# ScalarE's order of squares in an output projection, and four weight tiles in freed buffers

### Which function is being tuned?

```python
def _L0_attn_ref(x, Wqkv, bqkv, Wo, bo):
    ...
    out = jnp.einsum('bqk,bkd->bqd', attn, v)
    return jnp.einsum('bqd,dc->bqc', out, Wo) + bo
def _L0_ffn_ref(hidden_states, gate_w, up_w, down_w, fc1_w, fc2_w, expert_w, ln_gamma, ln_beta):
    ...
    h = jax.nn.relu(jnp.einsum('bsh,hi->bsi', hidden_states, up_w)) ** 2
    shared_out = jnp.einsum('bsi,ih->bsh', h, down_w)
    x_latent = jnp.einsum('bsh,hl->bsl', hidden_states, fc1_w)
    ...
    return _layernorm(shared_out + routed_out, ln_gamma, ln_beta)
x = x + _layernorm(_L0_attn_ref(_layernorm(x, axis=-1), ...), axis=-1)
x = x + _layernorm(_L0_ffn_ref(_layernorm(x, axis=-1), ...), axis=-1)
```

### Which lines change?

ScalarE's loop is split in two functions. The squares of y of chunk i no longer stand right behind its four writes of `ob`, but behind the squares and the square root of chunk i + 1. fc1 tiles 1 to 4 go to the buffers of Wo's first four tiles, each when the last chunk has used that tile; before, tiles 1 and 2 went to the buffer of `xs[0]` when chunk 6's y was stored and squared. The later tiles keep their five buffers, with numbers shifted by two.

```diff
 def ring_slot(n):
     if n == 0:
         return 0
-    if n < 3:
+    if n < 5:
         return 4 + n
-    return (n - 2) % 5
+    return (n - 4) % 5
...
-    wf += [at(f"wf{5 + s}", [128, 4096], BF16, (144 + 8 * s) * KB) for s in range(2)]
+    wf += [at(f"wf{5 + s}", [128, 4096], BF16, (112 + 8 * s) * KB) for s in range(4)]
...
             if n == 0:
                 g.wait_ge(o_mm, 32)
-            elif n < 3:
-                g.wait_ge(y_st[0], 64)
-                g.wait_ge(vy_sq, 28)
             elif n < 5:
+                g.wait_ge(o_mm, 56 + n)
+            elif n < 7:
                 g.wait_ge(o_ev, 64)
-            elif n == 5:
+            elif n == 7:
                 g.wait_ge(o_mm, 64)
-            elif n == 6:
+            elif n == 8:
                 g.wait_ge(ht_mm, 28)
...
-        for i in range(8):
+        def o_squares(i):
             for p in range(4):
                 s.wait_ge(o_ev, 8 * i + 2 * p + 2)
                 if p >= 2:
                     s.wait_ge(o_sq, 4 * i + p - 1)
-                elif i > 0:
-                    s.wait_ge(vy_sq, 4 * i + p - 1)
+                elif i > 1:
+                    s.wait_ge(vy_sq, 4 * i + p - 5)
                 s.activation(junk[p % 2][:], ob[i % 2][:, 1024 * p:1024 * p + 1024], AF.Square,
                              accum_out=so2[:, i, p:p + 1]).then_inc(o_sq, 1)
             s.wait_ge(o_var, i + 1)
             s.activation(c1[:, i, 5:6], c1[:, i, 4:5], AF.Sqrt, bias=epsc).then_inc(o_sd, 1)
+
+        def y_squares(i):
+            for p in range(4):
+                f = slice(1024 * p, 1024 * p + 1024)
+                if p >= 2 or i == 7:
+                    s.wait_ge(vy_sq, 4 * i + p - 1)
+                s.activation(junk[p % 2][:], xs[i % 2][:, f], AF.Square, bias=c1[:, i, 8:9],
+                             accum_out=vyq[:, i, p:p + 1]).then_inc(vy_sq, 1)
+
+        for i in range(8):
+            o_squares(i)
+            if i > 0:
+                y_squares(i - 1)
             s.wait_ge(h_bias, i + 1)
             for p in range(4):
                 f = slice(1024 * p, 1024 * p + 1024)
                 s.activation(ob[i % 2][:, f], xs[i % 2][:, f], AF.Identity,
                              bias=c1[:, i, 8:9]).then_inc(h_tok, 1)
...
+        y_squares(7)
```

More of the change, by code:

```diff
@@ L80, in ring_slot, with prev_tile @@
         return 0
-    if n < 3:
+    if n < 5:
         return 4 + n
-    return (n - 2) % 5
+    return (n - 4) % 5
+def prev_tile(n):
+    return max(m for m in range(n) if ring_slot(m) == ring_slot(n))
 def ring_count(n):
@@ L225, in build_program @@
     wo_ld = [sem(f"wo_ld{f}") for f in range(8)]
-    wf_ld = [sem(f"wf_ld{s}") for s in range(7)]
+    wf_ld = [sem(f"wf_ld{s}") for s in range(9)]
     wc_ld = sem("wc_ld")
@@ L310, in free_slot @@
                 g.wait_ge(o_mm, 32)
-            elif n < 3:
-                g.wait_ge(y_st[0], 64)
-                g.wait_ge(vy_sq, 28)
             elif n < 5:
+                g.wait_ge(o_mm, 56 + n)
+            elif n < 7:
                 g.wait_ge(o_ev, 64)
-            elif n == 5:
+            elif n == 7:
                 g.wait_ge(o_mm, 64)
-            elif n == 6:
+            elif n == 8:
                 g.wait_ge(ht_mm, 28)
             else:
-                m = 0 if n == 7 else n - 5
+                m = prev_tile(n)
                 if m < T_EX:
```

### Where does the old version spend its time?

One profiled execution on the slowest core, in us unless ns is written; L12 is line 12 of the kernel. 1 busy time (PEld: TensorE's weight loads), 2 busy tenths in 40 slices (PEclk: granted clock), 3 DMA queues, 4 the chain that ended last, 5 costly groups with the idle time before them and its releaser, 6 DMA issues.

```text
span 3418.0 us, 37844 instructions; the slowest of 8 cores (3400.3 to 3418.0 us)
## 1 busy us (share of the span) xinstructions
PE 3220.0 (94%) x16184; PEld 1557.6 (46%) x16184; DVE 661.0 (19%) x1049; ACT 483.0 (14%) x703; POOL 124.5 (4%) x239
## 2 busy tenths in 40 slices
PE   6889999999889999999999999999999999989974
PEld 2367446844444444444444444444444444434431
DVE  3378100043610011000000000000000000111387
ACT  2123100124630000000000000000100000000155
POOL 0000000000000000000000000000000000000000
PEclk9999999999999999999999999999999999999997
DMA  9583663514673334433435544455544445997674
GB/s 159 88 132 56 102 103 62 79 17 158 222 148 62 74 74 79 81 75 74 74 74 103 105 100 99 99 101 105 127 74 74 76 79 104 194 202 199 207 282 197
DMA packets 69718, 386.51 MB, mean 113 GB/s; under 512 B 8112, under 2 KB 8496, under 8 KB 34096
## 3 DMA queue, kind: packets, MB, share of 16 engines
q0 software_dynamic: 33840, 243.35, 41.4%
q1 hardware_dynamic: 35712, 140.73, 12.0%
HBM read 560.28 MB, written 67.11 MB: 184 GB/s over the span
## 4 chain that ended last, share of the span: by engine, by line
PE 81%; DMA 7%; DVE 4%; ACT 3%; issue 3%; DVEq 1%; SPq 0%; ACTq 0%; POOLq 0%
PE psp L564 36%; PE psp L640 23%; PE psp L386 9%; PE psp L395 6%; DMA pb_d<-stb 5%; PE psp L686 3%; PE psp L513 2%; PE psp L492 2%; DVE xc L705 1%; DVE xs L861 1%; ACT ob L1094 1%; DMA bet<-bet_d 1%; DVEq L725 1%; DVE pt L952 1%; DMA cs<-cst 1%
## 5 line engine op out<-in xcount | busy, mean ns | idle before, releaser
L564 PE MATMUL psp<-hid,wf 128*128 128x512 bf16 x5120 | 1110.9, 380 | 6.6 <-DMA wf<-Wf 5.5
L640 PE MATMUL psp<-wf,hb 128*128 128x512 bf16 x3456 | 757.4, 382 | 27.9 <-DVE stb L914 26.3
L564 PEld LDWEIGHTS psp<-hid,wf 128*128 128x128 bf16 x5120 | 501.8, 98 | 613.8 <-issue 13.6
L640 PEld LDWEIGHTS psp<-wf,hb 128*128 128x128 bf16 x3456 | 339.7, 98 | 444.3 <-issue 43.6
L905 DVE TENSOR_TENSOR hb<-rl 128x512 bf16<-128x512 bf16 x128 | 54.5, 426 | 1494.9 <-ACT rl L1121 1494.9
L386 PE MATMUL psp<-xc,w 128*128 128x512 bf16 x1024 | 231.9, 388 | 16.3 <-DVE xc L705 16.3
L640 PE MATMUL psp<-wf,moe 128*128 128x512 bf16 x1024 | 222.3, 379 | 1.6 <-DVE hb L905 1.6
L1121 ACT ACTIVATE rl<-psp 128x512 bf16<-128x512 f32 x128 | 76.4, 597 | 918.4 <-PE psp L564 918.4
L686 PE MATMUL psp<-wc,hb 128*128 128x512 bf16 x640 | 149.3, 398 | 27.0 <-DVE pt L925 27.0
L386 PEld LDWEIGHTS psp<-xc,w 128*128 128x128 bf16 x1024 | 100.4, 99 | 147.5 <-issue 33.4
L640 PEld LDWEIGHTS psp<-wf,moe 128*128 128x128 bf16 x1024 | 100.1, 98 | 122.7 <-issue 2.1
(11 more groups left out here) (142 smaller groups left out, 1499.7 us busy)
## 6 DMA issues: line engine op xcount, KB each, us to landing
wf<-Wup POOLq DMA_DIRECT2D x64, 1024.0 KB, 8.4
wf<-Wf POOLq DMA_DIRECT2D x32, 1024.0 KB, 8.8
wf<-WdA POOLq DMA_DIRECT2D x32, 1024.0 KB, 9.1
xc<-xb POOLq DMA_DIRECT2D x16, 1024.0 KB, 33.6
xs<-xn SPq DMA_DIRECT2D x8, 2048.0 KB, 9.7
y_d<-xs SPq DMA_DIRECT2D x8, 2048.0 KB, 7.7
pa_d<-sta SPq DMA_DIRECT2D x64, 256.0 KB, 8.2
stb<-pa_d SPq DMA_DIRECT2D x64, 256.0 KB, 5.9
```

The source lines that it names most:

```text
L564: mm = t.matmul(psp[:, f % 4], w[:, 128 * c:128 * c + 128], x[:, c] if nk == 32 else x[:, c, 512 * h:512 * h + 512], start=(c == 0), stop= ...
L640: mm = t.matmul(psp[:, tc], src[:, c, 128 * tc:128 * tc + 128], w[:, 512 * k:512 * k + 512], start=(is_start and k == 0), stop=(is_stop an ...
```

### How fast was the old version?

| | before |
|---|---|
| time, median of 3 runs | 3428.92 us (3421.43 to 3429.48) |
| profiled execution: time; span of its slowest core | 3419.53 us; 3418.0 us |
| spans of the cores; mean granted clock | 3400.3 to 3418.0 us; 0.975 to 0.980 |
| busy: PE, DVE, ACT, POOL | 94%, 19%, 14%, 4% |
| Wo matmuls, first to last start | 797.4 to 944.1 us |
| first steady fc1 stretch of TensorE begins | 973.29 us |
| issue to landing from 795 to 1060 us, median: `xs<-xn`, `y_d<-xs`, `wf<-Wf` | 9.7, 7.7, 16.6 us |
| of `wf<-Wf` from 780 to 1060 us, least and most | 8.9, 47.7 us |

### What was predicted before the run?

The prediction took the ScalarE and VectorE chain as the limit of the output projection, then TensorE. Gains of 22 us over seven turns and 5 us behind the last chunk, less 2 us for transfers, gave 3404 us, range 3391 to 3418.

### Faster or slower?

New time over old: 0.9934, so faster.

The kernel became faster: 3405.39 us as the median of six runs against 3429.2 us before (lowest run 3397.3 us against 3421.43), ratio 0.9934 with a 95% interval of 0.991 to 0.9957, that is 15 to 31 us of some 3425. Two of each six runs, of 3799 us and more, were in a slower state of the chip and are left out of the ratio; the medians of the others are 3399.1 and 3428.5 us. The profiled execution took 3411.39 us; the spans of its cores go from 3377.5 to 3409.8 us. On its slowest core, core 0, the output projection begins at 809.24 us, 12 us later than on the profiled core of before: the first 400 us ran at a granted clock of 0.90 there (0.95 on the core shown of before), in a stage that the change doesn't touch. Core 1 begins as late; on the six other cores the whole span is some 20 us shorter than before, as a mean.

A forecast was written before the change was run, and what follows sets the result against it.

The forecast's parts named there:

- The gain per chunk: Output projection: a turn of 19.9 us falls to TensorE's 16.8 us, so a chunk gains 3.1 us, not 4.5.
- The number of turns: Output projection: seven turns between chunks get shorter and together gain 22 us.
- The load and the store: Transfers of `xs`: a load of 9.7 us and a store of 7.7 us nearly fit in one turn.
- The term behind the last chunk: Behind the last chunk: TensorE's 5.5 us wait for an fc1 tile goes, counted as 5 us of gain.
- the last row would be ready by then: Behind the last chunk: the last chunk's row is ready once the 5.5 us tile wait is gone.
- The 2 us taken off for transfers: 2 us off the gain: `xs` reloads some 16 us later, next to a store; four tiles compete with the last load.
- The strongest way to the other side: Tiles or last `xs` load take 47.7 us; fc1's steady stretch begins at about 977, not 973.29 us; time 3433 us.

### Why was the prediction right, and where its terms were off?

**The main cause.** The squares of y stood on a chain that ran through ScalarE and VectorE in turn and set the pace of the output projection at 19.9 us a chunk. Put into the 5.6 us that ScalarE idled in each turn, they cost nothing, and TensorE sets the pace with 13.8 us of matmuls and 2.8 us of transposes: 16.6 us. ScalarE's order alone shortened the Wo part from 147.5 to 127.8 us; the tiles alone left it at 147.7 us. The whole change took 20.3 us out of the stage, and the time fell from 3429.2 to 3405.39 us, with 3404 us forecast. That it came so close is in part luck: 25 us were forecast for this stage, and single runs differ by more than the 5 us that are missing.

**The gain per chunk, forecast as 3.1 us and not the 4.5 us of the squares.** Right: 19.93 - 16.57 = 3.36 us. The limit that comes next was read from the profile before: the matmuls of a chunk and the transposes, at full clock. Taking the whole cost of what was moved would have been too much.

**The number of turns, forecast as seven, 22 us.** A little off. On cores without other waits the part from the first Wo matmul to the last takes 127.1 us after and 146.9 before, 19.8 us less: six slow turns lie in it, and the seventh only brings the last chunk's row earlier. The mean over the cores is 18.9 us, because four of the eight cores lost 1.7 to 4.5 us in one chunk (two cores of the kernel before lost 1.7 and 3.0 us). There a reload of `xs` started late: the store of y that it must wait for was under way together with fc1's tile 0. The chain of waits of core 3 (795 to 1000 us) and the timelines of TensorE (875 to 900 us) and VectorE (795 to 965 us) of the kernel after show it:

```profile
835.83 15.94 DMA y_d<-xs
...
852.32 22.34 DMA y_d<-xs
874.78 10.58 DMA xs<-xn
```

```profile
891.46 4.95 PE L543 MATMUL psp<-wo,ao 128*128 128x512 bf16 x16 [2.96 <-DVE ob L833]
```

```profile
885.47 2.35 DVE L864 SCALAR_TENSOR_TENSOR xs<-ob,c,xs 128x2048 f32<-128x2048 bf16 x1 [5.04 <-DMA xs<-xn]
```

Tile 0 was asked for at 859.35 us; the store took 22.34 us where the one before it took 15.94, and the reload itself an ordinary 10.58 us. VectorE's row waited 5.04 us for it, and TensorE 2.96 us for banks that VectorE then emptied late; the 16 matmuls behind that took 4.95 us instead of 3.5. On the four other cores VectorE waited 1.1 to 1.9 us for the same reload, and no chunk became longer.

**The load and the store, forecast to fit nearly in one turn (9.7 and 7.7 us).** Right, but narrowly. In the new order they leave 0.4 to 0.5 us apart, and the store lands only after some 15 us. With ScalarE's order alone, on a core that had fallen behind at tile 0, one store followed the other in 15.1 to 16.0 us, against the 16.6 us of TensorE's turn: by these rows the transfers of `xs` would be the next limit, closely behind TensorE.

**The term behind the last chunk, forecast as 5 us, less 2 us for transfers.** This was the step that was wrong in size: the part from the last Wo matmul to fc1's steady run gave 27.2 - 25.7 = 1.5 us. That the wait for the tile would go was right (with the tiles alone the part behind the Wo matmuls fell to 21.5 us). That the last row would be ready by then was wrong: its reload of `xs`, now later against the row that needs it and beside the tiles, took 21.4 us against the median of 9.7 us before, VectorE waited 9.3 us for it, and TensorE 4.38 us for VectorE's row and ScalarE's writes. With tile 2 and those behind it asked for only when that load had landed, it took 14.5 us, TensorE's wait was gone on most cores (0.4 us at a time on three), and the part fell to 20.9 us. The 2 us taken off for transfers were meant for this; by this run they cost 4.8 us behind the Wo matmuls.

**What the prediction didn't see: the two halves need each other.** Alone, the order is worth 7.9 us and the tiles 5.5 us; together 20.3 us, 6.9 us more than the sum. With the new order and the old buffers, fc1's tile 1 waits for chunk 6's later squares and its store out of `xs[0]`, is asked for 5.8 us later against the last Wo matmul, and takes 15.4 us to land instead of 9.5; TensorE then waits 16 us for the tile, and what lies behind the Wo matmuls grows from 27.2 to 38.9 us. In Wo's buffers the tile waits for neither.

**The strongest way to the other side** was that the tiles or the last load land so late that the gain is eaten. It was the right mechanism, in part: the fourth tile took 45.9 us to land and the slowest behind it 62.0, with 47.7 us feared, but it cost about 5 us, not the whole gain, since tile 1, the only one needed at once, stood first in its queue and landed after 13.4 us, in time. "DMA: Bandwidth & Descriptors" in the Trainium skill says, in the section "Issuing engines are not separate DMA queues", that transfers of the sync and gpsimd engines run on the same 16 DMA engines and interleave. The trace agrees: the last load of 2 MB into `xs` took 10.0 us with ScalarE's order alone (a store behind it, no tile), 14.5 us with tile 1 asked for ahead of it, and 21.4 us with tiles 1 to 4 asked for around it.

### What carries over to other kernels?

Work that nobody waits for soon, on an engine that a chain passes through, belongs into the idle time that the chain leaves on that engine; its worth is not its duration but the distance to the next limit, here 3.4 of 4.5 us a chunk. Delaying it also delays every buffer that it reads, so look at what is loaded there next and at what else will be moving at that time: here a weight tile had to leave that buffer for the gain to last. Ask for transfers in the order in which they are needed, and keep those that are not needed soon from starting beside one that is.

### What did the runs show of the hardware?

- A store issued right behind a load on the same queue landed late: the stores of y took 14.8 us as a median, against 7.7 us before, when they were issued some 10 us behind the load and it had landed. With ScalarE's order alone and no tile beside them they took 14.6 to 15.9 us. The loads hardly changed (9.8 and 9.7 us as medians).
- Tiles asked for 1.7 to 1.8 us apart on GpSimd's queue landed one after the other (13.4, 25.3, 36.3 and 45.9 us from their issues). The first, which TensorE needed at once, came in time.
- Behind two waits TensorE worked at a lower granted clock, so that each cost more than its length. The windows of core 3 before, and of core 0 after (us, busy times, granted clock, DMA share, GB/s):

```profile
947.00:954.00 7.00, 7.00 (x37) 3.11 (x34) 1.74 (x7) 6.04 (x12) 3.17 (x6) 1.00 0.46 60
959.60:969.50 9.90, 9.87 (x35) 3.93 (x36) 0.25 (x2) 9.27 (x13) 0.00 (x0) 0.71 1.00 217
```

```profile
957.40:961.60 4.20, 4.04 (x32) 3.08 (x32) 2.08 (x3) 4.20 (x6) 0.00 (x0) 0.50 1.01 189
```

  Before the wait of 5.48 us for the tile the clock was granted in full (2.4 GHz); in the stretch behind it the mean was 0.71, and 32 matmuls took 9.92 us instead of some 7. Behind the wait of 4.38 us in the kernel after it was 0.50, the level of 1.2 GHz, for the whole of the transposes, which took 4.12 us where those of a chunk without such a wait took 2.8 us with theirs. The loss is not in proportion to the wait: behind 16.45 us with ScalarE's order alone the mean was 0.84, and 32 matmuls took 8.37 us. "TensorE: Matmul & The Clock Gate" in the Trainium skill describes this in the section "HAM oscillation — how this bites in real kernels": a wait for a transfer is followed by work at the lower clock. The trace agrees, by these numbers; the second wait was for rows that a late transfer had held up.
